# First softmax attention of a one-core megakernel: softmax denominators summed on GpSimd, with TensorE multiplying only the sums

### What does this kernel compute?

```python
scores = jnp.einsum('bhqd,bhkd->bhqk', q, k) / scale      # d = 8
scores = jnp.where(causal, -inf, scores)
attn = jax.nn.softmax(scores, axis=-1)
ctx = jnp.einsum('bhqk,bhkd->bhqd', attn, v)               # d = 64
out = ctx.transpose(0, 2, 1, 3).reshape(B, T, HEADS * D_V) @ Wo
```

### What does the change do?

Where `WIDE` holds, GpSimd adds the exponentials of a half over its key tiles into a tile `total`; TensorE multiplies the ones by the finished total, four products of 512 columns a half; GpSimd instead of VectorE scales the outputs; there are four buffers `probs` instead of three, and one is released by the GpSimd addition instead of by the product with ones. The denominators are taken one round later.

```diff
-        NPB = 3
+        NPB = 4 if WIDE else 3
+            total = m.sb("total", [P, 2, GROUP, 512])
...
+        BEGINS = (1, ENDS[0] + 2)
+        ADDS = [[] for _ in range(SPG)]
+        for r in range(SPG):
+            half = STEPS[r][0]
+            first = ENDS[0] + 1 if half else 0
+            if r == first:
+                continue
+            if r == ENDS[half]:
+                ADDS[r] = [(256, 256, 0, False)]
+            elif r == ENDS[half] - 1:
+                ADDS[r] = [(128, 384, 0, r in BEGINS), (384, 128, 384, False)]
+                if r in BEGINS:
+                    ADDS[r].insert(0, (0, 128, None, True))
+            else:
+                ADDS[r] = [(0, 512, 0, r in BEGINS)]
...
+        def add_probs(pool, g):
+            t, r = divmod(g, SPG)
+            half = STEPS[r][0]
+            for n, (q0, nq, at, begins) in enumerate(ADDS[r]):
+                if n == 0:
+                    pool.wait_ge(p_ready, first_unit(g + 1))
+                    if r in BEGINS and t:
+                        pool.wait_ge(d_product, 2 * (t - 1) + half + 1)
...
+                out = total[:, half, :, q0:q0 + nq]
+                before = probs[:, (g - 1) % NPB, :].rearrange("p (c q) -> p c q", q=512)[:, :, q0:q0 + nq] if begins else out
+                if at is None:
+                    pool.tensor_copy(out, before).then_inc(summed, 1)
+                else:
+                    width = 256 if r in ENDS else 512
+                    src = probs[:, g % NPB, 0:GROUP * width].rearrange("p (c q) -> p c q", q=width)[:, :, at:at + nq]
+                    pool.tensor_tensor(out, before, src, ALU.add).then_inc(summed, 1)
...
-                    act.wait_ge(pv_done, (g - NPB + 1) * OB)
+                    old = g - NPB
+                    act.wait_ge(pv_done, (old + 1) * OB)
                     if WIDE:
-                        act.wait_ge(d_product, g - NPB + 1)
+                        act.wait_ge(summed, adds_through(old + ((old + 1) % SPG in BEGINS)))
...
-        def denominators(pe, g):
-            t, r = divmod(g, SPG)
-            half, units = STEPS[r]
-            if (r == 0 or r == ENDS[0] + 1) and 2 * t + half:
+        def denominators(pe, t, half):
+            pe.wait_ge(summed, adds_through(t * SPG + ENDS[half]))
+            if 2 * t + half:
                 pe.wait_ge(d_taken, 2 * t + half)
-            for i in sorted({piece[1] for unit in units for piece in unit}):
-                for n, unit in enumerate(units):
-                    for c, tile, q0, nq, at in unit:
-                        if tile == i:
-                            last = nc.tensor.matmul(psD[c * 32:(c + 1) * 32, q0 - half * 512:q0 - half * 512 + nq], ones[:, :],
-                                                    probs[:, g % NPB, n * 512 + at:n * 512 + at + nq], start=i == 0, stop=r == ENDS[half])
+            for c in range(GROUP):
+                last = nc.tensor.matmul(psD[c * 32:(c + 1) * 32, :], ones[:, :], total[:, half, c, :], start=True, stop=True)
             last.then_inc(d_product, 1)
...
-        TAKE, INVERT, SCALE, PROJECT, ADD = (0, 3, 7, 8, 9) if WIDE else (None, 4, 8, 9, 10)
+        SUM, INVERT, SCALE, PROJECT, ADD = (1, 3, 7, 8, 9) if WIDE else (None, 4, 8, 9, 10)
...
-                for g in range(NR):
+                for g in range(NR + TAIL):
+                    if WIDE and due(g, SCALE):
+                        normalise(pool, *due(g, SCALE))
+                    if g >= NR:
+                        continue
...
+                    if WIDE:
+                        add_probs(pool, g)
                     if m_turned(g) is not None:
                         send_maxima(pool, m_turned(g))
...
-                    if due(g, SCALE):
+                    if not WIDE and due(g, SCALE):
                         normalise(dve, *due(g, SCALE))
...
-                        if WIDE:
-                            denominators(pe, g)
+                    if WIDE and due(g, SUM):
+                        denominators(pe, *due(g, SUM))
```

More of the change, by code:

```diff
@@ L1526, in group_attention @@
         x_ready = m.sem("x_ready")
+        summed = m.sem("summed")
         d_product, d_taken = m.sem("d_product"), m.sem("d_taken")
@@ L1652, in scores, with adds_through @@
             last.then_inc(s_product, 1)
+        BEGINS = (1, ENDS[0] + 2)
[13 more added lines that the diff above has]
+                ADDS[r] = [(0, 512, 0, r in BEGINS)]
+        ADDED = [len(adds) for adds in ADDS]
+        def adds_through(g):
+            return (g + 1) // SPG * sum(ADDED) + sum(ADDED[:(g + 1) % SPG])
+        def add_probs(pool, g):
[6 more added lines that the diff above has]
+                        pool.wait_ge(d_product, 2 * (t - 1) + half + 1)
+                count = adds_through(g - 1) + n
+                if count:
+                    pool.wait_ge(summed, count)
+                out = total[:, half, :, q0:q0 + nq]
[6 more added lines that the diff above has]
+                    pool.tensor_tensor(out, before, src, ALU.add).then_inc(summed, 1)
         def exps(act, g):
@@ L1706, in take_denominators @@
         def take_denominators(act, t, half):
-            act.wait_ge(d_product, t * SPG + ENDS[half] + 1)
+            act.wait_ge(d_product, 2 * t + half + 1)
             if t:
@@ L1740, in hand_out, with normalise @@
                 sp.dma_start(spread[:, half, v, :], r_dram[k, half, v * heads:(v + 1) * heads, :].unsqueeze(1).to_broadcast([heads, P // heads, 512])).then_inc(spread_in[half], 16)
-        def normalise(dve, k, half):
-            dve.wait_ge(spread_in[half], 16 * OB * (k + 1))
+        def normalise(eng, k, half):
+            eng.wait_ge(spread_in[half], 16 * OB * (k + 1))
             if WIDE:
-                dve.wait_ge(o_taken, (2 * k + half + 1) * OB)
-            nc.vector.tensor_tensor(ctxT[:, half, :, :], ctxT[:, half, :, :], spread[:, half, :, :], ALU.mult).then_inc(c_ready, 1)
+                eng.wait_ge(o_taken, (2 * k + half + 1) * OB)
+            eng.tensor_tensor(ctxT[:, half, :, :], ctxT[:, half, :, :], spread[:, half, :, :], ALU.mult).then_inc(c_ready, 1)
         def project(pe, k, half):
@@ L1884, in _ @@
                         take_outputs(act, g)
-                    if WIDE and due(g, TAKE):
-                        take_denominators(act, *due(g, TAKE))
+                    if WIDE and due(g, SUM):
+                        take_denominators(act, *due(g, SUM))
             @block.tensor
```

### What did one profiled run look like?

One profiled execution on the slowest core, in us unless ns is written; L12 is line 12 of the kernel. 1 busy time (PEld: TensorE's weight loads), 2 busy tenths in 40 slices (PEclk: granted clock), 3 DMA queues, 4 the chain that ended last, 5 costly groups with the idle time before them and its releaser, 6 DMA issues. The chain is left out here.

```text
span 2971.1 us, 38266 instructions
## 1 busy us (share of the span) xinstructions
PE 2525.6 (85%) x14090; PEld 1255.4 (42%) x14196; DVE 1480.5 (50%) x3071; ACT 1140.9 (38%) x2090; POOL 420.3 (14%) x417
## 2 busy tenths in 40 slices
PE   5785476999999999995646899964899999979998
PEld 3554432344434444342534455432344444435454
DVE  6995265555555555532256211144777777711110
ACT  1114142344444444443400333313266666643332
POOL 3556331000000000001533000022000000000000
PEclk8895786899999999997667999986699999989999
DMA  1003257121211212003130000004111111000001
GB/s 38 1 0 115 66 180 230 48 73 54 76 56 59 74 55 77 25 22 91 64 99 0 0 0 0 0 17 112 38 39 60 41 45 55 15 12 0 0 0 28
DMA packets 132079, 146.22 MB, mean 49 GB/s; under 512 B 32130, under 2 KB 87263, under 8 KB 131161
## 3 DMA queue, kind: packets, MB, share of 16 engines
q1 hardware_dynamic: 126808, 139.41, 15.3%
q0 software_dynamic: 5120, 4.78, 0.5%
HBM read 98.46 MB, written 45.19 MB: 48 GB/s over the span
## 5 line engine op out<-in xcount | busy, mean ns | idle before, releaser
L1595 DVE TENSOR_REDUCE smaa_table<-bank 128x4 f32<-128x512 f32 x576 | 377.6, 688 | 359.8 <-PE bank L1577 275.3
L1661 ACT ACTIVATE smaa_probs<-bank 128x512 f32<-128x512 f32 x576 | 323.9, 597 | 513.7 <-PE bank L1651 367.3
L1595 DVE TENSOR_REDUCE smba_table<-bank 128x4 f32<-128x512 f32 x576 | 369.8, 688 | 113.7 <-PE bank L1577 85.6
L1661 ACT ACTIVATE smba_probs<-bank 128x512 f32<-128x512 f32 x576 | 315.7, 600 | 206.6 <-PE bank L1651 143.6
L1677 PE MATMUL bank<-smaa_probs,smaa_vs 128*64 128x512 f32 (+3 forms) x1536 | 319.0, 508 | 4.3
L1577 PE MATMUL bank<-smbo_ks,smbo_qs 84*128 84x512 bf16 (+2 forms) x896 | 242.4, 322 | 31.3 <-PEq L1311 20.7
L1577 PE MATMUL bank<-smao_ks,smao_qs 72*128 72x512 bf16 (+2 forms) x896 | 240.6, 319 | 10.1 <-PEq L1311 4.9
L162 DVE SCALAR_TENSOR_TENSOR ffn_act<-bank,g_s,ffn_gate 128x512 f32<-128x512 f32 x64 | 48.0, 751 | 403.2 <-ACT ffn_gate L200 383.4
L208 ACT ACTIVATE ffn_act<-bank,g_sh 128x512 f32<-128x512 f32 x128 | 87.9, 687 | 387.7 <-PE bank L263 387.7
L1648 PE MATMUL bank<-smao_qs,smao_ks 74*128 74x512 bf16 (+3 forms) x768 | 232.6, 332 | 4.3 <-DMA smao_qs<-sma_m 2.0
L1648 PE MATMUL bank<-smbo_qs,smbo_ks 86*128 86x512 bf16 (+3 forms) x768 | 230.9, 331 | 4.7 <-ACT smba_probs L1661 3.0
(11 more groups left out here) (266 smaller groups left out, 3637.5 us busy)
## 6 DMA issues: line engine op xcount, KB each, us to landing
sma_v<-smap_vout SPq DMA_DIRECT2D x8, 2048.0 KB, 8.7
smaa_vs<-sma_v SPq DMA_DIRECT2D x16, 1024.0 KB, 10.2
smaa_spread<-sma_r SPq DMA_DIRECT2D x64, 256.0 KB
smao_qs<-sma_q SPq DMA_DIRECT2D x64, 144.0 KB
smao_ks<-sma_k SPq DMA_DIRECT2D x64, 144.0 KB
smbo_qs<-smb_q SPq DMA_DIRECT2D x64, 144.0 KB
smbo_ks<-smb_k SPq DMA_DIRECT2D x64, 144.0 KB
moe_wi<-in_L_ffn_wi_dram SPq DMA_DIRECT2D x16, 256.0 KB, 6.1
```

Source lines behind the costliest of these rows:

```text
L1595: nc.vector.tensor_reduce(out, src, AX.X, ALU.max).then_inc(m_taken, 1)
L1661: nc.scalar.activation(probs[:, g % NPB, n * 512:(n + 1) * 512], psS[(first_unit(g) + n) % NS][:, :], ACT.Exp).then_inc(p_ready, 1)
```

### How long did it take before?

| | us |
|---|---|
| median of 3 runs | 2971.18 |
| the profiled execution's own time | 2972.8 |
| its span in the profile | 2971.1 |
| TensorE busy, whole span | 2525.6 |
| VectorE busy, whole span | 1480.5 |
| ScalarE busy, whole span | 1140.9 |
| GpSimd busy, whole span | 420.3 |

### What was predicted before the run?

TensorE, busy for 819.9 of the stretch's 826 us, was taken as the limit. From 2971 us, 128 saved on TensorE and 15 added for small stalls gave 2858 us, with a range of 2835 to 2915.

### Faster or slower?

New time over old: 1.0139, so slower.

The changed kernel took 3011.91 us (median of 4 runs, 3007.92 to 3014.7) against 2970.06 us before: a ratio of 1.0139, with a 95% interval of 1.0122 to 1.0157. It is 42 us slower; 2858 us had been forecast.

What follows compares the result with a forecast made beforehand.

Steps and rivals of the forecast that it cites:

- TensorE bounds the rounds and the change takes work off it: In the stretch of 826 us TensorE is busy for 819.9, so removing its work shortens the time almost one for one.
- The forecast saving of 128 us: TensorE's products with ones: 162 us of busy time removed, 34 us added for 256 new instructions, about 8 us saved a task.
- 43.6 were forecast: Time of each of the 16 tasks, forecast to fall from 51.6 us to about 43.6 us.
- GpSimd fits into a shorter task: GpSimd's additions, copy, scalings and sends take about 34 us a task, 78% of 43.6 us.
- the 4.2 us given to one of the densest rounds: TensorE's time in a densest round, against about 4 us of GpSimd; fourth buffer and round's delay should hide it.
- 15 us for small stalls: Charge for less time for denominators' transfers, TensorE waiting for sums in its own order, and last additions in the tail.
- shorter rounds leave the transfers of the denominators less time: One of the small stalls in the rounds, priced within the 15 us charged for all of them.
- the strongest way to a slower kernel: GpSimd's rate beside a busy VectorE: at the 256-element rate 71 us of GpSimd a task, about 3280 us in all.

### Why was the prediction wrong?

**The main cause.** The changed kernel is 42 us slower because the two waits for the denominators' chain of transfers (126.6 us of VectorE at the reciprocal, 99.7 us of GpSimd at the scaling) now reach TensorE, which had been idle for 6 of 826 us and became idle for 114 of 864. With both waits replaced by constants, and all transfers and additions kept, the kernel took 2870.06 us instead of 3011.91; with VectorE's alone 2983.26, with GpSimd's alone 3003.92. The wait simply moves to the other engine: with VectorE free, TensorE stood for GpSimd's results for 91.9 us, as long as it had stood for VectorE's maxima (92.0 us). The long waits come in the 12 of 16 tasks in which SyncE's loads for a later task stand close ahead of the chain. In the task right after the last of these the same kernel, with the same chain on the same queue but no loads, took 46 us instead of 58, and VectorE waited 1.0 us instead of 8.8.

**That TensorE bounds the rounds and the change takes work off it: right.** The products with ones fell from 162 us (the sum of their groups) to 35.8, where 34 were forecast for the new ones. The forecast saving of 128 us was too large: in the run without either wait TensorE was busy for 714 us, 106 less than the 820 before. The likely reason is that instructions overlap in the trace, so that the sum over groups counts time twice that the engine was busy once. So a task that nothing held up took 46 us, where 43.6 were forecast. With GpSimd's sums in full and no wait for a transfer, the kernel takes 2870 us, 12 above the 2858 forecast.

**That GpSimd fits into a shorter task: right, though it was taken to be faster than it is.** An addition of 2,048 elements took 4.52 us where about 4 were counted, more than the 4.2 us given to one of the densest rounds, and the stretch had 612 us of GpSimd, 38 us a task where 34 were forecast. Where no transfer held the rounds up, TensorE still waited only 15 to 17 us in all for the sums, all but 2 of them at the end. Cut to a quarter of the additions, the kernel still took 3000.75 us, 11 less.

**The step that failed: 15 us for small stalls, among them "shorter rounds leave the transfers of the denominators less time".** The mechanism was named and priced as a trifle, without its latency or the order of SyncE's issues being read. The trace of before had both. The transfer issued at 925.97 us was used at 937.95, 12.0 us later, and VectorE had already waited 2.16 us for it. And from issuing the denominators of a task's second half (905.43) to issuing their inverses (920.62) SyncE had 15.2 us; it spent 7 of them on issuing the loads for a later task, and the inverses followed the values after 8.0 us and took 4.2. With the denominators taken one round later and shorter rounds, 8.3 us are left (927.87 to 936.15). So the inverses follow the 1 MB of values after 1.1 us and take 10.3 us to land, and SyncE issues the spreading and the next half's denominators that much later. VectorE then waits for 8.5 to 9.9 us, GpSimd for up to 8.9, and TensorE for nearly 8, in twelve tasks.

The stalls cost twice: 114 us of idle TensorE instead of the 24 of the run in which ScalarE issued the denominators' transfer, and about 40 us more of busy time (749.7 against 710.6 us) for the same products at a granted clock of 0.92 instead of 0.99. Together that is the 129 us by which the stretch of that run is shorter (735 against 864).

**That the strongest way to a slower kernel was GpSimd's rate: wrong.** It was the chain of transfers. The denominators' transfer issued on ScalarE's queue, with nothing left out, made the changed kernel take 2885.13 us, 85 us less than before; the same edit in the kernel before changed nothing (2970.76 against 2970.45 us). So the idea of the change is good for 3%, and its failure is one of transfer order. That edit took the 8 KB off the shared queue and also let SyncE issue the loads earlier, and no run divides its 127 us between the two. The traces speak for the loads: behind a spreading, the denominators took 8.0 us on ScalarE's queue where they took 9.1 on SyncE's, while the inverses, no longer close behind the values, landed in 1.4 us instead of some 9.

### What carries over to other kernels?

Before shortening a loop, list each transfer issued in it that an in-order engine waits for, and compare its latency in the trace with the number of iterations left for it times the new length; a wait of 2 us that costs nothing today is a warning. Do the same for the engine that issues the transfers: write down what it issues and waits for, in order, and see which large load comes to stand just ahead of a small urgent transfer once the loop is shorter. Compare iterations that have the load with iterations that have none; the trace may already hold both. When a wait is removed and little comes of it, look for a second engine that waits for the same chain before giving up the theory: here 29 and 8 us alone became 142 together.

### What did the runs show of the hardware?

The 8 KB of denominators took 12.0 us to arrive when issued 1.2 us behind 512 KB of spreading, 9.1 us when issued 4.1 us behind it and 4.7 us when issued 8.4 us behind it. From ScalarE's queue, with the spreading on SyncE's, it was 8.0 us at 4.1 and 4.9 us at 8.2: a queue of its own hardly let them past. The 8 KB of inverses took 9.4 us close behind 1 MB of values, against 1.4 us when nothing large was ahead of them. The spreading moves slowly by itself; GpSimd's wait for it ended 13.1 us after its issue (887.19 to 900.27 us). DMA in the changed kernel from 949 to 958 us, while it is the large transfer under way, as tenths of the 16 transfer engines in 40 slices and then in all:

```profile
DMA  2111111112111110111111111110111111111111
...
DMA packets 286, 0.44 MB, mean 49 GB/s; under 512 B 62, under 2 KB 78, under 8 KB 286
## 3 DMA queue, kind: packets, MB, share of 16 engines
q1 hardware_dynamic: 254, 0.43, 13.3%
```

13.3% of 16 is about two engines, at 49 GB/s. The Trainium skill, "DMA: Bandwidth & Descriptors", section "Rules for kernel authors", says that a transfer whose outermost dimension is smaller than 16 is confined to at most that many engines. The spreading's source begins with a dimension of 2 heads (its target with 128 partitions), which by that rule leaves it two engines at most, and the trace agrees. That another shape would shorten the wait wasn't tried.

GpSimd added 2,048 float32 elements a partition in 4524 ns and 1,024 in 2358 ns. The Trainium skill, "GPSIMD Engine Reference", section "Elementwise — side-by-side cycle accounting", gives 4497 ns for a `tensor_tensor` addition of 2,048 float32 elements, and the trace agrees.
